# An eight-core vision tower: both attentions in 32 by 32 tiles, the experts' weights one expert per transfer

## The edit

The first attention takes the form of the second: `hx` holds two copies by parity, made from PSUM; the scores are 24 matmuls of 32 by 32 into three banks; the mask is applied into `pm`, two pieces on VectorE (two head pairs of three) and two on ScalarE; the product with the values is 48 matmuls of 32 by 32. `pbd`, its clearing and GpSimd's copies go. VectorE sums the first projection straight from PSUM. In the second attention only names and waits change. The weights of the experts `w1a` and `w2` are transferred one expert at a time, five transfers a pair in place of three, in rows of 3072 and 4608 bytes in place of 6144 and 9216.

```diff
-        hx = early[0:HALF, 0:2 * HH * T].rearrange("p (m h t) -> p m h t", m=2, h=HH)
-        hx1 = early[0:HALF, 0:4 * T].rearrange("p (m k t) -> p m k t", m=2, k=2)
+        hx = early[0:HALF, 0:4 * T].rearrange("p (m k t) -> p m k t", m=2, k=2)
         parity = sb("parity", [P, 2])
-        other1 = sb("other1", [HALF, 2, T])
-        pbd = early[:, 2 * HH * T:(2 * HH + HEADS) * T].rearrange("p (h t) -> p h t", h=HEADS)
...
             for n in range(EXPERTS // 2):
-                pair = slice(2 * n, 2 * n + 2)
-                sp.dma_start(w1a[:, pair, :], d["w1a"][:, pair, :]).then_inc(exp_in[n], 16)
+                for e in (2 * n, 2 * n + 1):
+                    sp.dma_start(w1a[:, e, :], d["w1a"][:, e, :]).then_inc(exp_in[n], 16)
                 sp.dma_start(w1b[:, n, :], d["w1b"][:, n, :]).then_inc(exp_in[n], 16)
-                sp.dma_start(w2[:, pair, :, :], d["w2"][:, pair, :, :]).then_inc(exp_in[n], 16)
+                for e in (2 * n, 2 * n + 1):
+                    sp.dma_start(w2[:, e, :, :], d["w2"][:, e, :, :]).then_inc(exp_in[n], 16)
             sp.dma_start(in_w[:, :, :], d["in_w"]).then_inc(scan_in, 16)
...
-                values = (B[4], B[3])[n]
-
...
                 pe.wait_ge(other_ready, n + 1)
+                pe.wait_ge(hx_ready, n + 1)
+                for m in range(2):
+                    for p in range(3):
+                        r = slice(32 * p, 32 * p + 32)
+                        for g in range(4):
+                            a = slice(32 * g, 32 * g + 32)
+                            ins = mm(B[4 + p][a, 64 * m:64 * (m + 1)], other[r, m, a], hx[r, m, :, a],
+                                     n == 0, n == 0 or m == 1)
+                ins.then_inc(s_mm, 1)
                 if n == 0:
-                    pe.wait_ge(hx_ready, 2)
-                    for g in range(4):
+                    keep_warm(2, B[1])
+                else:
+                    residual(1)
+                    step_weights(1, B[0])
+
+                pe.wait_ge(vx_ready, n + 1)
+                if n == 0:
+                    pe.wait_ge(masked, 2)
+                for half in range(2):
+                    if n == 1:
+                        pe.wait_ge(pm_turned, half + 1)
+                    if n == 1 and half == 1:
+
+                        pe.wait_ge(rs_ready, 1)
                         for m in range(2):
-                            a = 32 * g
-                            ins = mm(B[3][a:a + 32, m * HH * 32:(m + 1) * HH * 32], qk[:, 1, m, a:a + 32],
-                                     hx[:, m, :, a:a + 32])
-                    ins.then_inc(s_mm, 1)
-                    keep_warm(3, B[0])
-                    pe.wait_ge(pbd_ready, 6)
-                    pe.wait_ge(vx_ready, 1)
-                    for h in range(HEADS):
-                        half, pair, k = h // HH, h % HH // 2, h % 2
-                        ins = mm(B[5][32 * pair:32 * pair + 32, half * T:(half + 1) * T], vx[:, h, :], pbd[:, h, :],
-                                 k == 0, k == 1)
-                else:
-                    pe.wait_ge(hx_ready, 3)
-                    for m in range(2):
+                            spread_sums = mm(B[2][0:HALF, m * T:(m + 1) * T],
+                                             rsx[:, m * HALF:(m + 1) * HALF], ident)
+                        spread_sums.then_inc(rs_spread, 1)
+                    for k in range(2):
                         for p in range(3):
-                            r = slice(32 * p, 32 * p + 32)
+                            h = half * HH + 2 * p + k
                             for g in range(4):
                                 a = slice(32 * g, 32 * g + 32)
-                                ins = mm(B[4 + p][a, 64 * m:64 * (m + 1)], other1[r, m, a], hx1[r, m, :, a],
-                                         False, m == 1)
-                    ins.then_inc(s_mm, 1)
-                    residual(1)
-                    step_weights(1, B[0])
-                    pe.wait_ge(vx_ready, 2)
-                    for half in range(2):
-                        pe.wait_ge(pm_turned, half + 1)
-                        if half == 1:
-
-                            pe.wait_ge(rs_ready, 1)
-                            for m in range(2):
-                                spread_sums = mm(B[2][0:HALF, m * T:(m + 1) * T],
-                                                 rsx[:, m * HALF:(m + 1) * HALF], ident)
-                            spread_sums.then_inc(rs_spread, 1)
-                        for k in range(2):
-                            for p in range(3):
-                                h = half * HH + 2 * p + k
-                                for g in range(4):
-                                    a = slice(32 * g, 32 * g + 32)
-                                    ins = mm(B[3 + g][32 * p:32 * p + 32, 32 * half:32 * half + 32], vx[a, h, :],
-                                             pmT[a, h, :], k == 0, k == 1)
+                                ins = mm(B[3 + g][32 * p:32 * p + 32, 32 * half:32 * half + 32], vx[a, h, :],
+                                         (pm, pmT)[n][a, h, :], k == 0, k == 1)
                 ins.then_inc(pv_mm, 1)
-                keep_warm(3, (B[3], B[1])[n])
+                keep_warm(3, B[1])
...
-                    pe.wait_ge(exp_in[pair], 48)
+                    pe.wait_ge(exp_in[pair], 80)
...
-                act.wait_ge(qk_mm, 2 * n + 1)
                 if n == 0:
-                    act.activation(qk[:, 0, :, :], halves(B[1]), ACT.Copy).then_inc(qk_ready, 1)
-                    act.wait_ge(qk_ready, 1)
-                    for h in range(4):
-                        ins = act.activation(hx[:, :, h, :], qk[:, 0, :, :], ACT.Copy,
-                                             scale=cst[0:HALF, C_HEAD + h:C_HEAD + h + 1])
-                    ins.then_inc(hx_ready, 1)
+                    act.wait_ge(parity_ready, 1)
+                    act.wait_ge(first_summed, 1)
                 else:
-                    act.wait_ge(parity_ready, 1)
-                    for k in range(2):
-                        ins = act.activation(hx1[:, :, k, :], halves(B[1]), ACT.Copy, scale=parity[0:HALF, k:k + 1])
-                    ins.then_inc(hx_ready, 1)
+                    act.wait_ge(qk_mm, 3)
+                for k in range(2):
+                    ins = act.activation(hx[:, :, k, :], halves(B[1]), ACT.Copy, scale=parity[0:HALF, k:k + 1])
+                ins.then_inc(hx_ready, 1)
...
                 if n == 0:
 
-                    act.wait_ge(zeros, 2)
                     act.wait_ge(s_mm, 1)
-                    for a in (P // 2, P - 32):
-                        r = slice(a, a + 32)
-                        for i in range(2):
-                            c = slice(i * SEQ, (i + 1) * SEQ)
-                            act.activation(pbd[r, :, a + i * SEQ:a + (i + 1) * SEQ],
-                                           B[3][r, 0:HEADS * 32].rearrange("p (h j) -> p h j", h=HEADS)[:, :, c],
-                                           ACT.Copy, scale=mask[r, i * SEQ:i * SEQ + 1]).then_inc(pbd_ready, 1)
+                    for i in range(2):
+                        c = slice(i * SEQ, (i + 1) * SEQ)
+                        ins = act.activation(pm[:, :, :].rearrange("q (m p k) i -> q m p k i", m=2, p=3)[:, :, 2, :, c],
+                                             B[6][:, 0:4 * 32].rearrange("q (m k i) -> q m k i", m=2, k=2)[:, :, :, c],
+                                             ACT.Copy, scale=mask[:, i * SEQ:i * SEQ + 1])
+                    ins.then_inc(masked, 1)
+                    act.wait_ge(pv_mm, 1)
+                    act.activation(by_quarter(oT[:, :, :]), quarters, ACT.Copy).then_inc(o_ready, 1)
...
-            dve.wait_ge(qk_ready, 1)
-            summed = ch.step(V.tensor_reduce(l1[:, 0, :], qk[:, 0, :, :].rearrange("p m (b n) -> p (m b) n", n=SEQ), AX.X, ALU.add,
-                                    apply_absolute_value=True))
-            ch.after(summed)
+            dve.wait_ge(qk_mm, 1)
+            V.tensor_reduce(l1[:, 0, :], by_image(B[1][0:HALF, 0:2 * T]), AX.X, ALU.add, apply_absolute_value=True
+                            ).then_inc(first_summed, 1)
+            dve.wait_ge(first_summed, 1)
             ch.link(V.tensor_scalar(l1[:, 0, :], l1[:, 0, :], 1e-12, None, ALU.max))
...
-            V.tensor_tensor(qk[:, 1, :, :].rearrange("p m (b n) -> p (m b) n", n=SEQ), by_image(B[2][0:HALF, 0:2 * T]),
+            V.tensor_tensor(other[:, :, :].rearrange("p m (b n) -> p (m b) n", n=SEQ), by_image(B[2][0:HALF, 0:2 * T]),
                             l1[:, 1, :].unsqueeze(2).broadcast_to([HALF, 2 * CI, SEQ]), ALU.mult
                             ).then_inc(other_ready, 1)
 
-            dve.wait_ge(zeros, 2)
             dve.wait_ge(s_mm, 1)
-            for g in range(2):
-                r = slice(32 * g, 32 * g + 32)
```

(52 more changed lines are left out.)

## The program it belongs to

```python
# first attention: no softmax, q and k divided by their L1 norm over the 16 tokens
q, k = l1_normalize(q), l1_normalize(k)              # over axis -2, the tokens
kv  = einsum('bhnd,bhne->bhde', k, v)
out = einsum('bhnd,bhde->bhne', q, kv)
h = layernorm(h + out @ w_proj.T + b_proj)
# second attention and experts
h1 = ln(h); q, k, v = split(h1 @ qkv_w)
x = h + softmax(q @ k.T * 16 ** -0.5) @ v @ proj_w + proj_b
h2 = ln(x); cw = top-2 weights of h2 @ gate_w
for e in range(8):
    res += cw[:, e] * (gelu(h2 @ w1[e] + b1[e]) @ w2[e] + b2[e])      # 192 -> 768 -> 192
h = layernorm(h + x + res)
```

## The kernel as it stood

| | |
|---|---|
| median of 3 runs | 141.53 us (140.3, 141.56, 141.53) |
| profiled execution, its own time | 140.13 us |
| its span, slowest core (4) | 138.2 us, cores 137.0 to 138.2 |
| busy share of TensorE, VectorE, ScalarE, GpSimd | 89%, 48%, 43%, 19% |
| moved from memory, 5182 packets in all | 19.53 MB |
| granted TensorE clock, core 4 | 0.987 |
| first attention: copy of the first projection on ScalarE (`qk<-bank`) | 23.84 us, for 0.38 |
| experts' second-layer weights, last pair issued | 29.30 us |
| issue to landing, median: w1a, w1b, w2 of the experts | 23.1, 23.6, 26.2 us |
| matmuls of the experts' first layer, first and last start | 47.6, 73.8 us |
| DMA stream ends | near 72 us |

### One profiled run, no edit

How to read it: one execution, slowest core, us unless ns; L and a number is a source line. 1 busy time by engine, 2 the same in 40 slices (tenths; PEclk the granted TensorE clock), 3 DMA queues, 4 the chain that set the end, 5 groups by cost and what they waited for, 6 DMA issues and landing times.

```text
span 138.2 us, 2715 instructions; the slowest of 8 cores (137.0 to 138.2 us)
## 1 busy us (share of the span) xinstructions
PE 122.5 (89%) x1053; PEld 96.5 (70%) x1053; DVE 66.6 (48%) x197; ACT 59.4 (43%) x178; POOL 26.1 (19%) x37
## 2 busy tenths in 40 slices
PE   7999999979989999999999998976497868799970
PEld 3344577646956698999999985963396756489950
DVE  0048762626172543020110233475997999438762
ACT  3053222641441286604418202789758874022110
POOL 1011005304000400000000001008969640100001
PEclk9999999999999999999999999999959999999999
DMA  4899999999999999999940000000000000000000
GB/s 125 173 300 298 293 251 310 259 362 331 280 341 338 339 342 295 237 234 226 198 141 8 0 5 0 0 0 0 0 5 0 2 2 0 0 5 0 0 0 28
DMA packets 5182, 19.80 MB, mean 143 GB/s; under 512 B 969, under 2 KB 1618, under 8 KB 4466
## 3 DMA queue, kind: packets, MB, share of 16 engines
q1 hardware_dynamic: 5170, 19.63, 49.9%
HBM read 19.53 MB, written 0.10 MB: 142 GB/s over the span
## 4 chain that ended last, share of the span: by engine, by line
PE 57%; issue 15%; DVE 14%; ACT 8%; DMA 3%; POOL 1%; SPq 1%; POOLq 0%; DVEq 0%; ACTq 0%
PE mid L356 31%; PE bank L356 24%; DVE w L1228 6%; DVE w L1240 3%; ACT mid L922 3%; DMA pa<-in_pa 3%; POOL rstd L1327 1%; ACT early L831 1%; ACT b_sb L911 1%; DVE early L969 1%; PE bank L366 1%; DVE st L1016 1%; POOLq L96 0%; ACT w L900 0%; ACT w L906 0%
## 5 line engine op out<-in xcount | busy, mean ns | idle before, releaser
L1376 POOL TENSOR_TENSOR w<-b_sb,w 128x512 f32<-128x512 f32 x12 | 14.9, 1268 | 12.7 <-ACT b_sb L911 12.6
L356 PE MATMUL mid<-w,he 128*128 128x192 f32 x96 | 16.1, 326 | 0.0
L356 PE MATMUL bank<-h2T,w 128*128 128x128 f32 (+1 forms) x96 | 16.0, 280 | 0.0
L356 PE MATMUL mid<-h2T,w 128*128 128x128 f32 (+1 forms) x96 | 15.8, 283 | 0.0
L1228 DVE TENSOR_TENSOR_SCAN w<-mid,w 128x512 f32<-128x512 f32 x12 | 14.6, 1217 | 2.2 <-POOL w L1376 1.5
L356 PEld LDWEIGHTS mid<-w,he 128*128 128x128 f32 x96 | 15.5, 190 | 0.0
L356 PE MATMUL mid<-const-bfloat16-1.0 128*128 128x512 bf16 x49 | 14.8, 431 | 0.8 <-PEq L1479 0.8
L1327 POOL TENSOR_TENSOR rstd<-mv,half_neg 128x1 f32<-128x1 f32 x4 | 2.2, 548 | 68.9 <-DVE mv L1018 68.9
L922 ACT ACTIVATE mid<-w,decay 128x120 f32<-128x120 f32 x48 | 14.4, 351 | 1.7 <-DVE w L1228 1.7
L1157 DVE SCALAR_TENSOR_TENSOR acc<-mid,cw,acc 128x192 f32<-128x192 f32 x8 | 3.3, 418 | 23.5 <-PE mid L356 23.5
L356 PEld LDWEIGHTS bank<-h2T,w 128*128 128x128 f32 (+1 forms) x96 | 13.1, 189 | 0.5
(11 more groups left out here) (254 smaller groups left out, 193.3 us busy)
## 6 DMA issues: line engine op xcount, KB each, us to landing
w<-in_w SPq DMA_DIRECT2D x4, 1152.0 KB, 26.2
w<-in_w1a SPq DMA_DIRECT2D x4, 768.0 KB, 23.1
late<-in_tok_w SPq DMA_DIRECT2D x6, 480.0 KB, 9.4
late<-in_f SPq DMA_DIRECT2D x2, 864.0 KB, 25.8
w<-in_w1b SPq DMA_DIRECT2D x4, 384.0 KB, 23.6
qkv_w<-in_qkv SPq DMA_DIRECT2D x2, 432.0 KB, 16.3
f_w<-in_f SPq DMA_DIRECT2D x1, 864.0 KB, 28.1
xdt_wT<-in_xdt_wT SPq DMA_DIRECT2D x1, 576.0 KB, 14.2
```

Source lines behind the costliest of these rows:

```text
L356: return nc.tensor.matmul(o, l, r, start=first, stop=last)
L1376: G.tensor_tensor(hs[n % HS][:, :].rearrange("p (j t) -> p j t", j=SG), b_sb[g][:, :].rearrange("p (j t) -> p j t", j=SG), du[:, c, :].uns ...
```

## On the chip

Run time went up by 3.0%.

The changed kernel took 145.34 us (median of 4 runs, 143.98 to 147.43) against 140.92 us of the kernel before (4 runs, 140.24 to 141.56). The ratio is 1.0299, 95% interval 1.0213 to 1.0386: slower by 3%. The ratio compares fast runs alone, and of the four runs after, the one of 147.43 us counts as slow. The profiled execution took 143.98 us, the shortest of the four; its span is 141.8 us.

The account below looks back on a forecast made before the run. A serial chain through TensorE, VectorE and ScalarE in the first attention was taken to bound the kernel where changed. Terms 0.07 + 0.16 + 0.73 - 0.14 = 0.82 us off gave 140.5 us, range 139.4 to 141.5.

Parts of the forecast that it names:

- The first attention gains 0.82 us, 0.73 of it in the mask: First attention: 0.82 us off in sum, of which 0.73 from the mask in two ScalarE pieces in place of four.
- the scores started: First attention: scaled operand ready about 0.4 us sooner, but filler matmuls hold TensorE to 26.31, so only 0.07 us gained.
- the mask 0.28 sooner behind their start: First attention's scores: 0.88 us in 96-row matmuls becomes 0.72 in 32 by 32 form, 0.16 us gained.
- the mask itself: First attention: ScalarE's four pieces, 1.46 us, become two of at most 0.73, VectorE's two beside them; 0.73 us gained.
- the step from the values to their copy: First attention's product with the values: from 1.10 us to two times 0.62, 0.14 us lost.
- The second attention does the same work as before, so the gain travels to the end: Second attention unchanged, so the first attention's 0.82 us should travel through the TensorE-bound experts to the end.
- The transfers in smaller rows are not felt: Experts' weights: same bytes, last pair there near 55 us, needed by 73.8; two more transfers per pair not felt.
- The strongest way to the other side: Experts: shorter rows and eight more issues delay the first pair, TensorE waits 2 us, 142.7 us; slower by over 1%: 0.08.
- The range, 139.4 to 141.5 us: Whole kernel's time around 140.5 us; faster by over 1% 0.34, within 1% 0.58, slower by over 1% 0.08.

## Review

### Why the prediction was wrong

I forecast 140.5 us, a little faster; the kernel took 145.34 us against 140.92, 3.0% slower (2.1 to 3.9%). The main cause: TensorE ran out of instructions. They reach it in packets of 16384 bytes, here called blocks (the waits lie 254 of its records apart), and while the stream of the experts' weights is full these packets come late. The small tiles use up a block in 5.8 to 6.7 us, and under the full stream TensorE had the next only 6.0 to 9.3 us after the boundary. The cores lost 0.15 to 1.6 us at one boundary and had a gap of 0.7 to 2.6 at the next; on the chain of the worst core the waits are 1.33 and 2.38 us, and this core then had its clock at the half level for 3.41 us, some 1.7 us more. The time is that of the slowest core, in the profiled execution 141.8 us of span against 137.7 in the middle. Shown by runs: with the weights' stream held back until behind the attentions both waits vanish in all cores (that kernel takes 154.86 us, as its experts then wait for their weights); with 128 instructions added at the kernel's very start, which only moves the boundaries, the changed kernel takes 140.67 us, and with 66 added 146.34 us (ratios to the kernel before of 0.9963 and 1.0407).

Point by point:

- *The first attention gains 0.82 us, 0.73 of it in the mask.* Right in kind, too small: 1.5 us in most cores, 1.8 at most. From rows of both kernels: the scores started 0.16 us sooner (forecast 0.07), the mask 0.28 sooner behind their start (0.16), the mask itself saved 0.85 (0.73), the step from the values to their copy 0.11 (I had 0.14 lost, as 96 records took 1.01 us and not twice 0.62), and the variance's step 0.10. The forecast also misread what set the start of the scores: in both kernels they start right behind the end of VectorE's normalised operand (26.34 and 26.39 us before, 26.78 and 26.86 after), and not behind the fillers.
- *The second attention does the same work as before, so the gain travels to the end.* This step failed. It does the same work, but when its matmuls run TensorE may have no instructions. From the second attention's projections to the expert gate it took 12.36 us in every core before, and 12.6 to 16.1 after; 0.15 to 1.6 us more went ahead of the projections. I looked at waits for data and for engines, and took the supply of instructions for free, though the page of before listed an instruction queue with 8 packets and the chain's "issue". I counted the matmuls by their time alone: the values went from 12 matmuls to 48, the scores from 8 to 24, in all 206 records more, in a stretch that now lasts 2.4 us from the first score to the last value.
- *The transfers in smaller rows are not felt.* Right: alone they gave 141.33 us, ratio 0.9984 (0.9939 to 1.0028). The packets of the data stream went from 5170 to 6322 with the same bytes and nothing waited. With the tiles alone and the old transfers the kernel was still slower, 144.93 us, ratio 1.0232 (1.0139 to 1.0325).
- *The strongest way to the other side is a late first pair of experts, 142.7 us.* The side was right and the culprit wrong: not the weights came late but the instructions, behind the stream of the weights. The shorter rows show no part in it.
- *The range, 139.4 to 141.5 us.* It held the time of the same work with the boundaries elsewhere (140.67 us), not that of the kernel. Even there the gain is seen in the traces (24.1 us from the tokens to the expert gate, 25.6 to 26.0 before) and is not clear of noise in the kernel's time (ratio 0.9916 to 1.0011).

The Trainium skill, page "Runtime: NRT & Kernel Launch", section "Instruction fetch mechanics", says that instructions are fetched in 16 KiB blocks of 256 over a DMA queue of the sequencer's own, and that crossing a block is "mostly hidden". The trace agrees on the block (packets of 16384 bytes, waits 254 records apart) and not on the cost: here TensorE's records had gaps of up to 2.6 us at a crossing, and of 3.9 to 4.9 in the kernel with 66 instructions more.

What stays open: why one core's packets come at 4.9 and 6.9 us behind the boundary and another's at 3.6 and 5.1 in the same execution, and so which core will be the slow one. My first test of the theory, 104 small fillers put into the kernel before, showed no such wait: they took 2.76 us, stretched the block to 7.2 us or more, and its 1.8% of slowdown goes with their own time (0.95 us) and a lower clock in three cores. It turned the theory from the number of instructions to the time that a block of them lasts.

### What to carry to other kernels

Where many small matmuls run while the DMA engines are full, count TensorE's instructions as well as its time: see how long each block (about 256 instructions) lasts, and compare with the 6 to 9 us that the next needed here. The sign in a profile is a wait put down to "issue" in the middle of a batch, at the same instruction in every core, with a packet of the instruction queue under way. Moving the boundaries by some more fillers where the engine runs fillers anyway is a cheap test and, here, a cure of 4.7 us (145.34 to 140.67, or from 1.030 to 0.996 of the kernel before). That was 128 instructions more; 66 more did not help (146.34 us). A change whose gain hangs on where they fall has to be timed with them moved.

### What the runs showed of the hardware

- An instruction packet of 16384 bytes took 0.9 to 1.4 us to move during the attentions, in full stream and in an empty one alike; what differs is its start. At the first of the two boundaries it started 3.5 to 4.9 us behind the block's first record in the changed kernel and 0.6 to 1.4 us behind it with the weights' stream held back until behind the attentions; at the second 5.1 to 6.9 us behind in the changed kernel, and 1.1 to 1.9 us ahead with the stream held back.
- The 104 filler matmuls of 32 by 32 in bf16, all on the same quarter, took 26 ns each; in float32 tiles on different quarters 96 records passed in 1.01 us, about 10 ns each. So the shape alone does not give the price.
- In some cores a wait came with 3.41 or 6.83 us at the half level of the clock, a stretch that began within the wait or up to 1.9 us behind it, in others not: in the changed kernel cores 2, 3 and 7 had it (waits of 1.02, 1.28 and 2.38 us on their chains), cores 4 and 5, with 1.65 and 1.02 us, did not.
